# Written-out block loops, and a ring of three PSUM banks for the expert tiles

## What was changed

The loops over the blocks of a segment are ordinary Python loops on ScalarE, TensorE and VectorE, so that all instructions stand in the program one after the other, with constant addresses and wait values. The transposed rows of a tile no longer have a bank of their own (`ps_x`): they are written into the first 128 columns of the bank that takes the first layer's sums of the same tile, and there are three such banks instead of two. The transpose no longer waits for the copy of the tile before it, but for the ReLU of the tile three before it; the first layer no longer waits for the ReLU of the tile two before it. The number of banks in all is the same.

```diff
-        ps_h = ctx.enter_context(nc.psum_tensor("ps_h", [128, 2, 512], F32))
+        ps_h = ctx.enter_context(nc.psum_tensor("ps_h", [128, 3, 512], F32))
-        ps_x = ctx.enter_context(nc.psum_tensor("ps_x", [128, 512], F32))
...
-            return (ps_x, ps_y) if n % 2 == 0 else (ps_scan, ps_epi)
+            return (ps_h[:, 2, :], ps_y) if n % 2 == 0 else (ps_scan, ps_epi)
...
                 act.wait_ge(s_xTp, n + i + 1)
                 act.wait_ge(s_h1, n + i + 1)
-                act.activation(x_T[:, i % 2, :], ps_x[:, 0:128], ACT.Copy).then_inc(s_xT, 1)
+                act.activation(x_T[:, i % 2, :], ps_h[:, (n + i) % 3, 0:128], ACT.Copy).then_inc(s_xT, 1)
...
-                    m = act.activation(hid[:, i % 2, f, :], ps_h[:, i % 2, 128 * f:128 * (f + 1)], ACT.Relu,
+                    m = act.activation(hid[:, i % 2, f, :], ps_h[:, (n + i) % 3, 128 * f:128 * (f + 1)], ACT.Relu,
                                        bias=b1_sb[:, e, f:f + 1])
...
-            with act.Fori(0, NSLOT - 1) as blk:
+            for blk in range(0, NSLOT - 1):
...
-                with act.Fori(s0, s1) as s:
+                for s in range(s0, s1):
...
             def tile_transpose(n, i, used):
                 pe.wait_ge(s_xg[i % RING], 16 * used + 16)
-                pe.wait_ge(s_xT, n + i + 1)
-                pe.transpose(ps_x[:, 0:128], xg[:, i % RING, :], ident[:, :]).then_inc(s_xTp, 1)
+                if n + i >= 3:
+                    pe.wait_ge(s_hid, n + i - 2 + SEED2)
+                pe.transpose(ps_h[:, (n + i) % 3, 0:128], xg[:, i % RING, :], ident[:, :]).then_inc(s_xTp, 1)
 
             def tile_hidden(n, i, used):
                 pe.wait_ge(s_xT, n + i + 1 + SEED)
                 pe.wait_ge(s_w1c[i % WRING], 16 * used + 16)
-                pe.wait_ge(s_hid, n + i + 1)
                 for f in range(FC):
-                    m = pe.matmul(ps_h[:, i % 2, 128 * f:128 * (f + 1)], w1_cur[:, i % WRING, 128 * f:128 * (f + 1)],
+                    m = pe.matmul(ps_h[:, (n + i) % 3, 128 * f:128 * (f + 1)], w1_cur[:, i % WRING, 128 * f:128 * (f + 1)],
                                   x_T[:, i % 2, :], start=True, stop=True)
...
-            with pe.Fori(0, NSLOT - 1) as blk:
+            for blk in range(0, NSLOT - 1):
...
-                with pe.Fori(s0, s1) as s:
+                for s in range(s0, s1):
...
-            with dve.Fori(0, NSLOT - 1) as blk:
+            for blk in range(0, NSLOT - 1):
...
-                with dve.Fori(s0, s1) as s:
+                for s in range(s0, s1):
```

## The computation

```python
h = _layernorm(x) * (1 + ca) + sa
x = x + ga * attn(h)
h = _layernorm(x) * (1 + cb) + sb
x = x + gb * ffn(h)

# attn: a scan over the tokens 64..255, window of 64 rows
def step(buf, q_i):
    ki = concatenate([buf, zeros((B, 1, D))], axis=1)
    scores = einsum('bwd,d->bw', q_i[:, None, :] * ki, w2_w) + w2_b[0]
    alpha = softmax(scores, axis=1)
    v_i = einsum('bwd,bw->bd', ki, alpha)
    return concatenate([buf[:, 1:, :], v_i[:, None, :]], axis=1), v_i
# then y = tanh(v) * h + h, and a layer norm

# ffn: top 2 of 8 experts for each token, gates by softmax of the two logits
hid = relu(x @ W1[e] + b1[e])      # 128 -> 512
y   = hid @ W2[e] + b2[e]          # 512 -> 128
```

## Baseline

| | before |
|---|---|
| median of 3 runs | 1058.29 us (1054.02 to 1061.53) |
| profiled execution | 1057.15 us, span 1055.2 us |
| mean granted TensorE clock | 0.768 of full speed |
| TensorE matmul busy | 696.9 us (66%) |
| VectorE busy | 687.7 us (65%) |
| ScalarE busy | 431.6 us (41%) |
| GpSimd busy | 431.6 us (41%) |
| DMA, mean over the span | 91 GB/s |

### One profiled run, no edit

How to read it: one execution, slowest core, us unless ns; L and a number is a source line. 1 busy time by engine, 2 the same in 40 slices (tenths; PEclk the granted TensorE clock), 3 DMA queues, 4 the chain that set the end, 5 groups by cost and what they waited for, 6 DMA issues and landing times. The chain is left out here.

```text
span 1055.2 us, 27835 instructions
## 1 busy us (share of the span) xinstructions
PE 696.9 (66%) x8150; PEld 651.4 (62%) x8151; DVE 687.7 (65%) x3289; ACT 431.6 (41%) x1482; POOL 431.6 (41%) x572
## 2 busy tenths in 40 slices
PE   2236114335358988888896797979669898249970
PEld 2125113325257878888786697979659788249960
DVE  5592447888887586757677587877866868450034
ACT  0341222232310756556470282828307556206740
POOL 7490110010001746546450473736236564117770
PEclk8558556575665999889896697969859989659995
DMA  9930000000001424344330553536134463116663
GB/s 174 149 100 1 10 10 12 11 10 20 4 16 38 145 87 130 100 107 124 89 94 13 138 162 100 156 106 165 47 93 132 130 164 109 25 41 173 181 164 103
DMA packets 92277, 95.85 MB, mean 91 GB/s; under 512 B 11665, under 2 KB 65361, under 8 KB 92178
## 3 DMA queue, kind: packets, MB, share of 16 engines
q1 hardware_dynamic: 79474, 72.49, 27.2%
q0 software_dynamic: 10624, 21.26, 7.7%
q10 hardware_dynamic: 2080, 1.05, 0.4%
HBM read 72.59 MB, written 19.01 MB: 87 GB/s over the span
## 5 line engine op out<-in xcount | busy, mean ns | idle before, releaser
L632 POOL DMA_INDIRECT xg<-h_dram,take_row x162 | 158.3, 977 | 209.0 <-DVE give_row L1361 148.6
L640 POOL DMA_INDIRECT y_dram<-y_out,give_row x162 | 165.4, 1021 | 120.8 <-ACT y_out L780 82.5
L773 ACT ACTIVATE hid<-ps_h,b_sb 128x128 f32<-128x128 f32 x648 | 185.6, 375 | 0.9 <-issue 0.3
L994 PE MATMUL ps_h<-x_T,w_cur 128*128 128x128 f32 x1296 | 176.2, 280 | 8.6 <-ACT hid L773 8.6
L1002 PE MATMUL ps_y<-w_sb,hid 128*128 x1296 | 174.0, 277 | 8.1 <-ACT y_out L780 6.6
L994 PEld LDWEIGHTS ps_h<-x_T,w_cur 128*128 128x128 f32 x1296 | 160.8, 194 | 18.8 <-issue 17.5
L1002 PEld LDWEIGHTS ps_y<-w_sb,hid 128*128 128x128 f32 x1296 | 158.5, 193 | 10.5 <-issue 10.5
L767 ACT ACTIVATE x_T<-ps_x 128x128 f32<-128x128 f32 x162 | 44.6, 276 | 173.4 <-PE ps_x L987 160.8
L614 POOL TENSOR_TENSOR rstd<-mv,eps_t 128x4 f32<-128x4 f32 x32 | 6.6, 207 | 239.4 <-DVE mv L1184 181.9
L1442 DVE SCALAR_TENSOR_TENSOR prod<-wgt,cross 128x1 f32<-128x1 f32 (+3 forms) x192 | 33.5, 174 | 104.7 <-ACT wgt L761 101.1
L761 ACT ACTIVATE wgt<-cross 128x1 f32<-128x1 f32 (+3 forms) x192 | 61.9, 322 | 83.3 <-DVE cross L1456 44.9
(11 more groups left out here) (226 smaller groups left out, 1419.1 us busy)
## 6 DMA issues: line engine op xcount, KB each, us to landing
w_cur<-in_L_ffn_W_dram SPq DMA_DIRECT2D x162, 256.0 KB
yc<-y_dram SPq DMA_DIRECT2D x32, 256.0 KB
x_sb<-in_L_attn_feature_dram SPq DMA_DIRECT2D x32, 128.0 KB, 10.0
h_dram<-h_row SPq DMA_DIRECT2D x16, 256.0 KB
out_dram<-yc SPq DMA_DIRECT2D x64, 64.0 KB
ring_rows<-v_rows SPq DMA_DIRECT2D x48, 64.0 KB
xg<-h_dram,take_row POOLq DMA_INDIRECT x162, 3.3
y_dram<-y_out,give_row POOLq DMA_INDIRECT x162, 2.6
```

The source lines that it names most:

```text
L632: pool.indirect_dma_start(xg[:, q, :], None, h2_dram[0:TOK * (blk0 + nb), :], bass.IndirectOffsetOnAxis(take_row[:, tile0 + n:tile0 + n + ...
L640: pool.indirect_dma_start(y_dram, bass.IndirectOffsetOnAxis(give_row[:, tile0 + n:tile0 + n + 1], 0), y_out[:, q, :], None).then_inc(s_giv ...
L773: m = act.activation(hid[:, i % 2, f, :], ps_h[:, i % 2, 128 * f:128 * (f + 1)], ACT.Relu, bias=b1_sb[:, e, f:f + 1])
L994: m = pe.matmul(ps_h[:, i % 2, 128 * f:128 * (f + 1)], w1_cur[:, i % WRING, 128 * f:128 * (f + 1)], x_T[:, i % 2, :], start=True, stop=True)
```

## Expected

Scan ticks were taken as a loop through three nearly equal engines, with VectorE setting the order at block starts. The ring gave about 0 and the written-out loops 11 us: 1058 - 11 = 1047 us, range 1030 to 1063.

## Timing with the edit

About level: a run takes 0.45% more time than it did.

The change made the kernel slower, by a little: 1062.88 us (median of 20 runs, 1058.75 to 1070.03) against 1058.81 us (20 runs, 1053.34 to 1063.61), a ratio of 1.0045 with a 95% interval of 1.0028 to 1.0062. In the two later series of runs the kernel before took 1062.7 and 1063.2 us, so only ratios are compared across series. A profile is of one execution, and executions differ by 4 us and more, so the totals of two profiles settle nothing here; their parts do.

What follows compares the result with a forecast made beforehand.

Steps and rivals of the forecast that it cites:

- The ring of three banks is worth about 0.: Scan ticks: first-layer waits of 8.6 us in 18 pieces reappear at the transpose, nothing added; worth about 0.
- The one tick that the prediction looked at: One scan step of one expert tile, where the ReLUs end 0.2 us before TensorE gets there, so nothing is added.
- The way that the prediction had named to the other side: Scan ticks: ScalarE late, transposes and tiles behind wait for ReLUs; 20 us added, 1078 us; slower by over 1%: chance 0.12.
- 0.2 us in 100 ticks: Scan ticks: the assumed delay from late ReLUs, adding 20 us and, without the gain at the starts, giving 1078 us.
- About 11 us as gone: Block starts: written-out loops, without jumps back or register arithmetic, remove about 11 us of 17.5 us of VectorE's waits.
- VectorE sets the order there: Block starts: VectorE sets the order, so TensorE's issue waits show up on it as 12.0 us of transpose waits.
- some time would remain: First entry of a segment: loads of the tiles' experts into registers remain, so some of the 17.5 us stays.
- The loops were taken as a gain on every engine.: Blocks: written-out loops remove jumps back and register arithmetic at a block's start; about 11 us gained.

## Looking back

### Why the prediction was wrong

The prediction was 1047 us, 1.1% faster, and the time was 1062.88 us, 0.45% slower. Three of its steps failed. The main cause of the outcome is that two losses outweigh a gain of which only a part reached the end of the kernel. The transpose that now stands behind a wait costs 0.35 to 0.75%, and TensorE's longer code about 0.5%; the written-out code of ScalarE and VectorE returns 0.6 to 0.8%. Ratios below are to the kernel before, taken in the same series of runs.

**"The ring of three banks is worth about 0."** This step failed first. It was right that the wait for the ReLU three tiles back would only move from the first layer to the transpose (8.6 us before, 11.2 us after, 18 times each). It overlooked that the transpose used to run during that wait. Now it stands behind it, and the first layer behind the transpose. The one tick that the prediction looked at has no such wait; in the two of a block that do, the steps grew from 1.85 to 1.95 us and from 2.38 to 2.50 (medians of the first four blocks with tiles), and in sum over the nine blocks with tiles by 2.4 of the 3.8 us that all steps of these blocks lost. The ring with the old loops made the kernel 0.75% slower (0.47 to 1.03). With all loops written out, the added wait alone, with the banks as before, made it 0.35% slower than the kernel before (0.15 to 0.56), where without that wait the same loops measured 0.9988. The steps of the nine blocks with tiles took 3.2 us more with that wait alone and 6.1 us more with the ring alone. The way that the prediction had named to the other side, transposes behind late ReLUs, was the right one; its condition (0.2 us in 100 ticks) was too large, as the wait comes in 18 ticks.

**"About 11 us as gone" at the block starts.** The prediction took 17.5 us of VectorE's waits, 12.0 for TensorE's transposes and 5.5 of its own issue, let VectorE set the order at a block's start, and credited 11 us to the end. VectorE does open its nine blocks with tiles 12.4 us earlier in sum, but that this is near 11 is luck. The 5.5 us are gone; the 12.0 us are 13.3 now. TensorE's issue waits at the first transposes, put down to the jumps, were 13.7 us and still are 11.8 without any jump; 12.3 of the 13.7 stood at the first blocks of the three segments, and for those the prediction itself had said that some time would remain.

What failed in the mechanism is that VectorE sets the order there. In the five blocks that follow another of their segment its start was 7.8 us earlier, and the exponential of the second scan step still came 1.9 us later than before (1.7 of them by a lower granted clock in this execution). A second way ends last there: ScalarE copies the new rows, SyncE stores them in four pieces, and TensorE weighs the old rows when the stores have landed. That way had gained 3.9 us up to the copy, and lost as much in the issue of the stores, 16.5 us in place of 12.7. With 10.8 us of idle work put on VectorE at the block starts, the ratio was 1.0035, against 1.0045 for the change: for the kernel as a whole VectorE's start is not what counts, though it may in the blocks that open a segment. What ScalarE's and VectorE's written-out code does bring is 0.6 to 0.8%: with those two looped again the ratio rose from 1.0045 to 1.0108, and with TensorE looped in both it was 0.9991 with their code written out and 1.0075 without. It goes with the new rows: in the five blocks the copy started 51.9 to 53.5 us after the end of the steps in every profile with those two written out, and 55.9 to 56.0 us in every one with them looped. Which of the two engines brings it was not tested.

**The loops were taken as a gain on every engine.** On TensorE they were a loss. With TensorE alone looped again the ratio fell from 1.0045 to 0.9991. Instruction packets of 16 KB on one queue were 30 in every run with TensorE looped and 69 in every one with it written out. In the same runs the issue of the four ring stores in the five blocks took 12.4 to 12.7 us with TensorE looped, and 15.0 to 16.5 us with it written out. Those stores are on the way that sets the second step. That it is the loading of the code that holds up the stores is argued from their being in the same microseconds. All 32 stores that took 0.74 us or more, in five profiles with TensorE written out, overlap a packet; 18 of the 208 others do, so a packet does not always slow one. In 395 to 400 us of the change one packet was loaded, one store took 1.40 us in place of 0.6, and TensorE paused 2.19 us inside a batch of matmuls. No run took the loading away and left the code.

The Trainium skill's page "Runtime: NRT & Kernel Launch", section "Instruction fetch mechanics", states that TensorE's instruction memory is larger than that of most engines. It states that this memory is filled in 16 KiB blocks. It states that a taken branch whose target lies outside the loaded window stalls until the target has been fetched. The traces agree with the block size on TensorE's queue (1.13 MB in 69 packets; on the queue that follows ScalarE and VectorE a packet has 8 KB, 0.50 MB in 61). They fit the difference between engines: VectorE stalled 1.7 to 2.0 us at three block starts in each run with its loops, and at none without them, while TensorE's looped code took only 30 packets. The same section gives that stall as a reason to prefer full unrolling and calls the crossing of a block mostly hidden. Here the first holds for ScalarE and VectorE taken together; for TensorE the measurement, 0.5% slower when written out, decides against it.

By their sizes the three add up: with the loops alone at 0.9988, the ring takes the kernel to 1.0045, about 6 us; TensorE's code is about 6 us by the run that puts its loops back; ScalarE's and VectorE's code returns about 7 us. Each of these differences is uncertain by 3 to 4 us, and the timelines account for 3 to 6 us of the ring's share.

### What to carry to other kernels

When a wait is moved to an earlier instruction of the same engine, all that stood between the two places goes behind the wait; ask what ran there for nothing, even if the wait itself keeps its length. Before a gain at one engine's start is credited, follow the other ways to the first instruction that joins them, and test it by adding idle work there: if the time stays, taking work out there is not likely to shorten it. Write loops out engine by engine and time each: here the two engines of which one stalled at the jump gained, and TensorE, whose loops took few packets, lost.

### What the runs showed of the hardware

A queue's count of instruction packets tells which engine's code is loaded again: TensorE's went from 30 to 69 packets when written out, for the same 8150 matmuls, while the queue that follows ScalarE and VectorE went down, from 69 or 70 with their loops to 61 or 62 without. In the five profiles with TensorE written out, the issue of a 64 KB store on SyncE took 0.74 us or more only while such a packet was being moved (32 stores, up to 2.01 us; 0.6 otherwise). A batch of 128 small matmuls with their weight loads (1.4 us) paused for 0.5 to 2.8 us before its last four or five matmuls, twice in each of these five profiles, and never in the three with TensorE looped.
